# Lane loads of the distance matrix issued from two queues in place of one, in a one-core alignment and expert kernel

## The edit

Lanes 0, 2, 4 and 6 are issued by ScalarE, behind its square roots and ahead of `minus` and `minus_r`; lanes 1, 3, 5 and 7 stay with the sync queue. Both issuers wait for `cleared` and, ahead of each load, for the stores of the half in which the lane lies.

```diff
@@ block.sync
                 sp.dma_start(*dist_store(part)).then_inc(dist_stored[part // DIRS], 16)
             sp.wait_ge(cleared, 2)
-            for lane in range(LANES):
-                if lane * LANE_COLS % P == 0:
-                    sp.wait_ge(dist_stored[lane * LANE_COLS // P], 16 * DIRS)
+            for lane in range(1, LANES, 2):
+                sp.wait_ge(dist_stored[lane * LANE_COLS // P], 16 * DIRS)
                 sp.dma_start(*lanes_load(lane)).then_inc(lane_in[lane], 16)
             sp.dma_start(xnT[meeting, 0, :], const_meet).then_inc(table_in, 16)
@@ block.scalar
+            sc.wait_ge(cleared, 2)
+            for lane in range(0, LANES, 2):
+                sc.wait_ge(dist_stored[lane * LANE_COLS // P], 16 * DIRS)
+                sc.dma_start(*lanes_load(lane)).then_inc(lane_in[lane], 16)
             nc.scalar.activation(minus[:], ident, ACT.Copy, scale=-1.0).then_inc(minus_ready, 1)
             nc.scalar.activation(minus_r[:], ident, ACT.Copy, scale=-1.0).then_inc(minus_ready, 1)
```

## What the kernel has to compute

```python
D = sqrt(maximum(aa + bb - 2.0 * ab, 0.0))      # 256 x 256 for each batch
# R[i, j] = D[i, j] + min(R[i-1, j], R[i, j-1], R[i-1, j-1]), first row and column cumulative
...
i_idx, j_idx, valid = _backtrack(R, T_small, T_large)
expanded = zeros((T_large, d)).at[j_idx].add(small[i_idx] * valid)
x = x + tanh(g_xattn[0]) * expanded
x = x + tanh(g_ffn[0]) * moe(_layernorm(x))
```

## Where the time went without the edit

| | |
|---|---|
| three runs, us | 247.51, 247.27, 246.37 |
| profiled execution, us | 247.21 |
| its span, us | 245.3 |
| PE, DVE, ACT, POOL busy, us | 200.9, 199.8, 124.2, 33.9 |
| mean granted clock of TensorE | 0.93 |
| chain that ended last | PE 48%, DVE 38%, DMA 4%, issue 4%, SPq 2%, ACT 2% |
| of it, DMA Dk<-dist_dram | 3% |
| DMA | 19.38 MB in 13894 packets, mean 79 GB/s |

### One profiled run, no edit

How to read it: one execution, slowest core, us unless ns; L and a number is a source line. 1 busy time by engine, 2 the same in 40 slices (tenths; PEclk the granted TensorE clock), 3 DMA queues, 4 the chain that set the end, 5 groups by cost and what they waited for, 6 DMA issues and landing times.

```text
span 245.3 us, 3366 instructions
## 1 busy us (share of the span) xinstructions
PE 200.9 (82%) x869; PEld 142.7 (58%) x869; DVE 199.8 (81%) x881; ACT 124.2 (51%) x227; POOL 33.9 (14%) x27
## 2 busy tenths in 40 slices
PE   7950476665678788935799999999998999999995
PEld 2640444453545456522357568787886778878884
DVE  3872788999999998897795778768899998999973
ACT  3250044657865644790066389655554664555640
POOL 8000000000000000006600010006442220222400
PEclk9995559988999999995589999999999999999999
DMA  6046669821111112000000000042474041411201
GB/s 220 0 127 123 96 239 372 300 80 39 60 55 42 58 42 70 16 0 1 3 0 0 0 0 3 7 128 70 165 203 123 13 116 47 128 43 43 79 9 43
DMA packets 13894, 19.38 MB, mean 79 GB/s; under 512 B 1828, under 2 KB 9508, under 8 KB 13620
## 3 DMA queue, kind: packets, MB, share of 16 engines
q1 hardware_dynamic: 13556, 18.51, 24.9%
q10 hardware_dynamic: 320, 0.67, 0.7%
HBM read 15.27 MB, written 3.83 MB: 78 GB/s over the span
## 4 chain that ended last, share of the span: by engine, by line
PE 48%; DVE 38%; DMA 4%; issue 4%; SPq 2%; ACT 2%; ACTq 0%; DVEq 0%; POOL 0%; POOLq 0%
DVE ring L828 10%; PE bank L1224 9%; PE bank L1226 9%; PE bank L1225 9%; DVE mring L823 7%; DVE mring L821 6%; PE bank L1095 5%; DMA Dk<-dist_dram 3%; DVE act_lo L1025 3%; DVE act L1011 2%; DVE lab L870 2%; DVE junk L882 2%; DVE DT L803 2%; SPq L466 2%; PE bank L1207 2%
## 5 line engine op out<-in xcount | busy, mean ns | idle before, releaser
L1133 PE MATMUL bank<-ring,c 128*128 128x256 f32 (+2 forms) x80 | 26.7, 418 | 30.8 <-DVE ring L828 30.8
L707 ACT ACTIVATE silu<-bank 128x512 f32<-128x512 f32 x42 | 25.0, 599 | 33.1 <-PE bank L1226 33.1
L828 DVE TENSOR_TENSOR_SCAN ring<-mring,Dk 128x33 f32<-128x33 f32 x142 | 32.2, 227 | 8.0 <-DMA Dk<-dist_dram 7.6
L1133 PEld LDWEIGHTS bank<-ring,c 128*128 128x128 f32 x80 | 14.5, 206 | 40.7 <-DVE ring L828 27.1
L603 ACT ACTIVATE K<-bank,c 128x256 f16<-128x256 f32 (+2 forms) x40 | 17.6, 510 | 40.6 <-PE bank L1134 40.6
L1011 DVE TENSOR_TENSOR act<-silu,bank 128x512 f32<-128x512 f32 x42 | 28.7, 685 | 10.2 <-ACT silu L707 7.9
L1025 DVE TENSOR_TENSOR act_lo<-act,act_hi 128x512 fp32r<-128x512 f32 x42 | 34.8, 829 | 0.3 <-ACT act_hi L713 0.3
L1224 PE MATMUL bank<-xT_hi,gu_hi 128*128 128x512 f32 x82 | 33.2, 405 | 0.8 <-DVE act L1016 0.8
L1226 PE MATMUL bank<-xT_hi,gu_lo 128*128 128x512 f32 x82 | 32.6, 398 | 0.0
L1225 PE MATMUL bank<-xT_lo,gu_hi 128*128 128x512 f32 x82 | 32.3, 394 | 0.0
L821 DVE TENSOR_TENSOR mring<-ring 128x32 f32<-128x32 f32 x142 | 27.4, 193 | 5.9
(11 more groups left out here) (185 smaller groups left out, 351.5 us busy)
## 6 DMA issues: line engine op xcount, KB each, us to landing
score_wide<-score_dram SPq DMA_DIRECT2D x16, 256.0 KB, 3.2
gu_w<-w_gu SPq DMA_DIRECT2D x1, 2688.0 KB, 11.4
sign_dram<-K SPq DMA_DIRECT2D x16, 128.0 KB, 1.7
dn_w<-w_down SPq DMA_DIRECT2D x1, 1344.0 KB, 14.9
score_mix<-score_dram SPq DMA_DIRECT2D x8, 160.0 KB, 3.2
dist_dram<-DT SPq DMA_DIRECT2D x4, 256.0 KB, 2.4
Dk<-dist_dram SPq DMA_DIRECT2D x8, 128.0 KB
masks<-sign_dram SPq DMA_DIRECT2D x15, 64.0 KB
```

Source lines behind the costliest of these rows:

```text
L707: nc.scalar.activation(silu[:, v % 2, :], bank[v % 2][:], ACT.Silu).then_inc(silu_ready, 1)
L828: nc.vector.tensor_tensor_scan(out=ring[:, u, :], data0=mring[:, u, :], data1=Dk[:, :, t], initial=FAR, op0=ALU.min, op1=ALU.add)\
L1133: mm(dst, ident, left, start=True, stop=False)
```

## Timing with the edit

The kernel now needs 0.59% more time.

| | before | after |
|---|---|---|
| median of 19 runs, us | 247.63 | 248.89 |
| lowest to highest, us | 246.37 to 248.16 | 247.92 to 250.76 |
| profiled execution, us | 247.21 | 250.39 |
| its span, us | 245.3 | 248.6 |
| chain: DMA, all transfers | 4% | 7% |

The ratio is 1.0059, with a 95% interval of 1.0043 to 1.0075: the kernel is slower by 1.46 us (0.0059 x 247.63), and the interval leaves 1.1 to 1.9. The medians differ by 1.26.

What follows compares the result with a forecast made beforehand. DVE's recurrence bounds the kernel, and lane loads bound DVE in its first steps. Gains of 2.1 + 0.6 = 2.7 us, cut to 2.3 for lanes landing in pairs, gave 244.9 us, range 243.2 to 247.4.

Steps and rivals of the forecast that it cites:

- What bounds the start of the sweep: First 14 scan steps on DVE: lane loads bound them, with 2.56 us of the 9.42 us spent waiting for lanes.
- I take the limit to be how one queue feeds them: Lane loads: DMA share 0.61 against 0.85 leaves room; two queues give about 125 GB/s, 2.1 us saved.
- Lane 0 ahead by 0.6 us: First lane load: leaves the queue where two stores lie ahead of it, an estimated gain of 0.6 us.
- ScalarE's issues free: ScalarE, free from 17.96: four issues of about 0.6 us ahead of minus, needed at about 28, no cost.
- Carried through to the end: Whole sweep and what follows: the gain at the sweep's start carries through to its end; no size of its own.
- The other side: Sweep's start: rate stays 90 GB/s, lanes 6 and 7 land together, steps 12 and 13 behind; costs 1 us; slower 0.06.

## Afterwards

### Why the prediction was wrong

The prediction was 244.9 us in a range of 243.2 to 247.4, with 0.66 for faster. The kernel became slower by 1.46 us, 248.89 us as the median.

**The main cause.** The lane loads have one total rate, 88 to 95 GB/s for most of the time, with one queue and with two. It is held by the partitions that they write: with the odd lanes written eight partitions further up it rose to 150. With two queues two lanes share this rate, and the even lane, which the sweep wants first, comes later than it did when each lane had the whole rate. In the profile of the change lane 2 was used 2.88 us behind lane 1 in place of 1.45. Counted from the last square root, lanes 2, 4 and 6 were used 1.46, 1.74 and 1.17 us later than before, and the fifteenth scan came at 16.38 us instead of 15.21: 1.17 of the 1.46 us. With each lane split into halves for the two queues, so that both worked on the same lane, the kernel took 247.53 us against 247.78, and with all loads on ScalarE's queue alone 247.32.

**What bounds the start of the sweep: right, with a smaller room.** It said that 2.56 us of the first 14 steps were waits for lanes. With loads to 16 partitions each, from the sync queue alone, those waits went, the rate was 205 GB/s and the kernel took 244.58 us against 247.78, with half of the distances left at the fill value. The 14 steps took 7.32 us there and not 6.86, so the waits had been 2.10 of the 9.42 us; the rest is what the steps that ask for a lane take more. The prediction's gain, 2.1 us, was all of it.

**"I take the limit to be how one queue feeds them": the step that failed.** It read a DMA share of 0.61 as free room that a second queue could use, and counted 2.1 us for it. The share stayed at 0.61 and the rate at 93 GB/s with two queues. When the odd lanes were written eight partitions further up, with all else as in the change, the share was 0.59 and the rate reached 150 GB/s (103 to 107 in its first two microseconds). With loads of 4 partitions the share was 0.31 at 81 GB/s. The share follows how many rows a load has; it is no measure of what room is left. The trace of the kernel before had a sign against a limit of the queue: from 18 to 19 us, while the stores ran, the sync queue alone moved 487 of the 488 packets, nearly all of them of 512 B, and the rate was 249 GB/s.

A rule that fits the rates of the lanes as they lie, of the loads to 16 partitions and of the odd lanes eight partitions up is in the Trainium skill, SBUF — State Buffer, section "Door 1: The DMA port swizzle": DMA reaches SBUF through 16 ports, and bits 2 to 4 and bit 6 of the partition number pick the port. By it the partitions of one lane (lane, lane + 16, ...) lie on 4 ports, those of lanes 0 to 3 all on the same 4; the loads to 16 partitions reach 8, and so do two lanes of which one lies eight partitions up. At the 27.2 GB/s that the page gives for a port, 4 ports make 109 GB/s and 8 make 218, an estimate. By that rule, the traces agree: 93 GB/s for the first, 205 and at most 150 for the other two, the last well short of 218. By it lanes 4 to 7 have 4 other ports, and a lane of each half at once should be faster. The traces agree at most in part: with lanes 0 to 3 on ScalarE's queue and 4 to 7 on the sync queue the rate was 146 GB/s from 25.4 to 25.8 us, while both moved packets. But in the change, counted by packets (256 to a lane), lanes 2 and 5 were in flight together from 25.4 to 26.5 us, and the rate stayed at 95.

The Trainium skill, DMA: Bandwidth & Descriptors, section "Issuing engines are not separate DMA queues", says that transfers started from different engines run on the same 16 DMA engines and interleave, and that several issuers only save issue time. This case's trace agrees: 93 GB/s with two queues and with one.

**Lane 0 ahead by 0.6 us: wrong.** The first scan started 5.79 us behind the last square root before and after. Lane 0 left the queue of the stores, but it now shared with lane 1. Where it left that queue and lane 1 was not loaded beside it, it was ahead: by 0.41 us with all eight loads on ScalarE's queue, by 0.77 with lanes 0 to 3 there and 4 to 7 on the sync queue, in one execution each.

**ScalarE's issues free: right.** The four issues took 4.82 us, with the waits for the stores, in place of 2.4; `minus` moved from 17.47 to 23.41 us, and TensorE first needed it near 30. With all eight loads on ScalarE's queue it moved to 25.07 and the kernel was no slower.

**Carried through to the end: right in the main.** The fifteenth scan moved by 1.17 us, the last scan by 1.23, and the median of the runs by 1.26.

**The other side.** The way to slower that the prediction named, at 248.2 us and with a chance of 0.06, was that the total rate stays and that two steps come behind a lane 6 which lands together with lane 7. Its premise was what happened, and the profile of the change shows lane 6 as the last that was waited for. It was that before too, and what cost the time is that it came 1.17 us later. The chance was far too small: the share alone could not tell a limit of the queue from one of the destination, and the 249 GB/s of one queue spoke against the former. Still, with the even lanes on the sync queue and the odd ones on ScalarE's, lane 5 was the late one in the profile (fifteenth scan at 16.36 us) while the time was 248.20 us against 248.02, ratio 0.9975 to 1.0044. So that two lanes share is shown; that the cost always sits on lane 6 is not, and why that kernel's median shows no clear loss stays open.

### What to carry to other kernels

A DMA share below 1 isn't free bandwidth: before adding a queue, compare the rate of transfers of the same piece size that write more partitions, and ask which partitions are written. Where transfers write the same groups of partitions, a second queue gives them no more rate, and if they are consumed in order, the earlier one comes later; if both queues are to be used, let both carry parts of the same transfer. To make such loads faster, spread one load, or the loads in flight, over more groups of partitions.

### What the hardware showed beyond that

Eight rows of 16 KB each, 16 partitions apart and in pieces of 512 B, moved at 93 GB/s; the same bytes to 16 rows, 8 partitions apart, at 205 GB/s. Where a queue already had three loads in line, loads that the other queue issued at 21.19 us began to move only between 24 and 25 us, so two queues do not share evenly by themselves.

TensorE's granted clock adds a spread of its own behind the sweep. The stretches of the kernel before, 122 to 128 us, then those of the change, 124 to 130:

```profile
122.00:128.00 6.00, 6.00 (x17) 3.28 (x18) 5.52 (x23) 3.32 (x8) 0.00 (x0) 0.75 0.00 0
```

```profile
124.00:130.00 6.00, 6.00 (x11) 2.52 (x12) 5.75 (x24) 3.39 (x9) 0.00 (x0) 0.51 0.00 0
```

TensorE had been waiting for VectorE's sums, with gaps, at 1.2 GHz, and then worked without a gap. Before, the 2.4 GHz came back at 125 us, and in the change near 130. The same four matrix products took 3.35 us before and 3.71 in the change, but 1.91 us in the execution with the parity swapped, where the clock was back at 2.4 GHz ahead of them. This goes with one profiled execution of the change being 3.3 us longer and that of the swapped kernel only 0.6, with nearly the same delay in the sweep, and it is why the effect has to be taken from many runs.
